# Second layer: the value product turned, with the value weight applied at the end of each block

## The chip, the cores and the metric

The kernel runs on one core of one Trainium2 chip. The metric is the device time of one execution in microseconds (us). TensorE is called PE below, VectorE DVE, ScalarE ACT, GpSimd POOL, and SyncE, which issues the DMAs, SP. Each engine works through its own queue in order and waits on semaphores for the others.

## The reference

Two attention layers over 4096 nodes with 256 features, each followed by a residual addition and a layer norm:

```python
# layer 0
local_scores = where(adj, (masked_x @ Wlq) @ (x @ Wlk).T * scale, -1e9)
max_score = maximum(max(local_scores, 1), maximum(global_scores, es))
le, ge, ee = exp(local_scores - max_score), exp(global_scores - max_score), exp(es - max_score)
denom = sum(le, -1) + ge + ee
x1 = _layernorm(x + maximum(le/denom @ (x @ Wlv + blv) + ge/denom * gV + ee/denom * eV, masked_x))
# layer 1, mask = adj.T
scores = where(mask, (x1 @ Wq.T) @ (x1 @ Wk.T).T, -1e30)
attn = where(mask, softmax(scores, 1), 0)
out = _layernorm(x1 + attn @ (x1 @ Wv.T))
```

## The kernel before

**Tiling.** Each layer has 8 blocks of 512 queries, and a block has 16 pairs. A pair is 256 keys (two groups of 128) against the block's 512 queries, and its exponentials are one tile of 128x1024. So there are 256 steps: 0 to 127 are layer 0 and 128 to 255 layer 1 (`STEPS` is 128, `TOTAL` 256). The kernel keeps fp32 accuracy by splitting each operand in a high and a low fp32r part and multiplying high x high, high x low and low x high.

**A step.** In step t, PE multiplies exponentials and values of pair t (`values_product`, L814) and then computes the scores of pair t + 20 (`scores`, 12 matmuls of 512 columns, L658 as all `split_mm` work). DVE adds the mask to the scores in PSUM and stores them in one of 20 slots (L1135), updates the running maximum (L1151) and subtracts the row maximum from pair t + 2 (L1180). ACT takes the exponential (L963) and rounds it to `probs_hi` (L913). POOL subtracts to get `probs_lo` (L606). At a block's steps 13 and 14, PE transposes the running maximum and spreads the row maxima (L793, L799).

**The value product.** The values (`x1 @ Wv.T`, with a column of ones for the denominator) are computed once per layer, stored in DRAM (`v_kept`) and loaded again for each pair into a ring of three buffers (`vring`). The exponentials are stationary, the values move with 258 or 256 columns, and queries are output rows:

```python
nc.tensor.matmul(acc[:, j, 0:W], hi, v[:, 0:W], start=first, ...)
nc.tensor.matmul(acc[:, j, 0:D], hi, v[:, W:ROW], start=False, ...)
nc.tensor.matmul(acc[:, j, 0:W], lo, v[:, 0:W], start=False, ...)
```

These are L810, L811 and L812, run for 4 query tiles and 2 key groups, so 24 matmuls a pair. After a block's last pair, ACT copies the four banks of `ps_acc` to `accs`. PE may not start the next block's sums before that.

**Between the layers.** Steps 120 to 127 have no scores, as layer 1's last keys need layer 0's last block. After step 127 comes a stretch written out by hand. It has the 16 value products of layer 1 (192 matmuls of 256 columns), the 8 remaining pairs of scores (`BETWEEN`, pairs 140 to 147), the last keys (8 transposes), and on DVE and ACT the closing of block 7 (`epilogue` steps, the layer norm). Pairs 142 and 143 need the last keys. Pairs 144 to 147 belong to block 9. The row maxima of block 8 need pair 143.

**Banks.** Scores, keys, queries and values of one kind or another go through three PSUM banks in turn. The n-th use waits until DVE has emptied use n - 3 (`free_bank`).

**The end.** The last block's sums are finished tile by tile (`last_values_products`), and DVE, POOL and ACT close each tile of 128 rows (`last_rows_of`, L1297 to L1313) while PE sums the next.

## Time and profile before

| | |
|---|---|
| time, median of 3 runs | 1644.76 us (1644.62 to 1645.39) |
| the profiled execution's own time | 1644.02 us |
| span in its trace | 1642.2 us, 1.8 us less than its time |
| PE busy | 1622.2 us, 99% |
| PE weight loads | 1470.5 us, 90% |
| DVE busy | 1211.7 us, 74% |
| ACT busy | 892.9 us, 54% |
| POOL busy | 678.5 us, 41% |

Matmuls overlap in the trace: a row's duration (0.28 us for 258 columns) is longer than the distance to the next row's start. What a matmul costs is that distance, not its duration. `probs_hi`, `probs_lo` and the scores of this kernel are shown as f32 in PE's rows. PE stands still for 20 us of the span in all. The granted clock is at its full level of 2.4 GHz except for a few us near 35 us and again at the end.

### The profile page before, as it was taken

The numbers are of one execution on the slowest core, as the hardware profiler recorded it, in microseconds if no ns is written. First come the engines' busy times: TensorE is split into PE (matmuls) and PEld (weight loads), VectorE is DVE, ScalarE is ACT, GpSimd is POOL, SyncE is SP. The second block draws the span as 40 slices with busy tenths as digits, with TensorE's granted clock in tenths as the row PEclk, the third lists the DMA queues.
The fourth block names the chain that finished last, engine by engine and source line by source line (L and its number), as shares of the span: only waits on it lengthen the run. The fifth ranks groups of instructions, "written<-read, shape, count | busy, mean of one in ns | idle before, by whom it ended". The sixth has DMA issues, their size and how long they took to land.

```text
span 1642.2 us, 25818 instructions
## 1 busy us (share of the span) xinstructions
PE 1622.2 (99%) x10388; PEld 1470.5 (90%) x10388; DVE 1211.7 (74%) x1615; ACT 892.9 (54%) x987; POOL 678.5 (41%) x316
## 2 busy tenths in 40 slices
PE   8999999999999999999999999999999999999998
PEld 7889999998999989988899898989899898989998
DVE  5777787787878778788796766766667676767983
ACT  4435455555655555556555454555555555556564
POOL 4004344444444444435343143434434344444566
PEclk9999999999999999999999999999999999999999
DMA  9445444445445454554445634343343344334344
GB/s 266 129 146 157 135 122 141 138 142 150 143 112 156 133 157 136 160 156 147 137 147 188 219 116 123 116 133 116 113 133 119 126 125 126 121 102 143 121 155 155
DMA packets 179478, 232.30 MB, mean 141 GB/s; under 512 B 75040, under 2 KB 137888, under 8 KB 179360
## 3 DMA queue, kind: packets, MB, share of 16 engines
q1 hardware_dynamic: 179360, 230.66, 46.4%
q8 instruction: 82, 1.34, 0.3%
q14 instruction: 36, 0.29, 0.1%
HBM read 183.37 MB, written 30.47 MB: 130 GB/s over the span
## 4 chain that ended last, share of the span: by engine, by line
PE 93%; DVE 3%; POOL 1%; DMA 1%; SPq 1%; issue 1%; ACT 1%; POOLq 0%; DVEq 0%; ACTq 0%
PE ps_s L658 47%; PE ps_acc L810 15%; PE ps_acc L812 14%; PE ps_acc L811 14%; PE ps_s L683 1%; POOL x_acc L641 1%; DVE run L1151 1%; PE ps_s L793 0%; SPq L453 0%; DMA xslab<-in_x_dram 0%; PE ps_s L799 0%; DVE slots L1135 0%; DMA vring<-v_kept 0%; DVE ebuf L1214 0%; DVE slots L1180 0%
## 5 line engine op out<-in xcount | busy, mean ns | idle before, releaser
L606 POOL TENSOR_TENSOR probs_lo<-slots,probs_hi 128x1024 fp32r<-128x1024 f32 x256 | 631.2, 2467 | 918.7 <-ACT probs_hi L913 918.6
L658 PE MATMUL ps_s<-q_split,keys_hi 128*128 128x512 f32 x2048 | 642.6, 395 | 2.7 <-DVE vring L1077 0.8
L810 PE MATMUL ps_acc<-vring,probs_hi 128*128 128x258 f32 x2048 | 583.3, 285 | 4.7 <-DMA vring<-v_kept 2.1
L812 PE MATMUL ps_acc<-vring,probs_lo 128*128 128x258 f32 x2048 | 580.5, 283 | 0.0
L963 ACT ACTIVATE slots<-slots 128x1024 f32<-128x1024 f32 x256 | 271.5, 1061 | 565.4 <-DVE slots L1180 565.2
L811 PE MATMUL ps_acc<-vring,probs_hi 128*128 128x256 f32 x2048 | 578.5, 282 | 0.0
L1135 DVE TENSOR_TENSOR slots<-ps_s,mask 128x512 f32<-128x512 f32 x512 | 348.7, 688 | 246.6 <-PE ps_s L658 242.6
L658 PEld LDWEIGHTS ps_s<-q_split,keys_hi 128*128 128x128 f32 x2048 | 366.9, 188 | 75.6 <-DVE q_split L1077 7.0
L658 PE MATMUL ps_s<-q_split,keys_lo 128*128 128x512 f32 x1024 | 402.8, 393 | 0.0
L810 PEld LDWEIGHTS ps_acc<-vring,probs_hi 128*128 128x128 f32 x2048 | 386.8, 189 | 15.0 <-issue 3.5
L811 PEld LDWEIGHTS ps_acc<-vring,probs_hi 128*128 128x128 f32 x2048 | 390.6, 191 | 10.4
L812 PEld LDWEIGHTS ps_acc<-vring,probs_lo 128*128 128x128 f32 x2048 | 389.1, 190 | 0.0
L1180 DVE TENSOR_TENSOR slots<-slots,ps_s 128x1024 f32<-128x1024 f32 x256 | 309.2, 1210 | 10.5 <-PE ps_s L799 9.8
L1151 DVE TENSOR_TENSOR run<-run,slots 128x1024 f32<-128x1024 f32 x224 | 302.7, 1351 | 0.9
L913 ACT ACTIVATE probs_hi<-slots 128x1024 fp32r<-128x1024 f32 x256 | 271.2, 1060 | 18.6 <-PE ps_acc L812 11.4
L913 ACT ACTIVATE mask<-adj 128x1024 bf16<-128x1024 uint8 x256 | 266.7, 1043 | 1.9 <-DMA adj<-in_adj_dram 1.9
L658 PEld LDWEIGHTS ps_s<-q_split,keys_lo 128*128 128x128 f32 x1024 | 192.3, 188 | 43.7
L1077 DVE TENSOR_TENSOR q_split<-ps_s,q_split 128x512 fp32r<-128x512 f32 x48 | 31.0, 686 | 56.7 <-ACT q_split L913 56.7
L913 ACT ACTIVATE q_split<-ps_s 128x512 fp32r<-128x512 f32 x48 | 26.2, 597 | 47.8 <-PE ps_s L683 25.7
L658 PE MATMUL ps_s<-w_v,keys_hi 128*128 128x256 f32 x256 | 48.4, 288 | 1.3 <-DVE staging L1077 0.5
L658 PEld LDWEIGHTS ps_s<-w_v,keys_hi 128*128 128x128 f32 x256 | 40.5, 193 | 3.3 <-DVE vring L1077 1.0
L913 ACT ACTIVATE vring<-ps_s 128x512 fp32r<-128x512 f32 x27 | 16.2, 599 | 44.9 <-PE ps_s L658 44.9
(122 smaller groups left out, 720.6 us busy)
## 6 DMA issues: line engine op xcount, KB each, us to landing
vring<-v_kept SPq DMA_DIRECT2D x256, 514.0 KB, 3.5
adj<-in_adj_dram SPq DMA_DIRECT2D x64, 256.0 KB, 3.9
v_kept<-vring SPq DMA_DIRECT2D x27, 514.0 KB, 3.8
rows_max<-in_L_gnn_masked_x_dram SPq DMA_DIRECT2D x16, 512.0 KB, 6.0
xslab<-in_x_dram SPq DMA_DIRECT2D x8, 512.0 KB, 7.7
e_kept<-ebuf SPq DMA_DIRECT2D x8, 512.0 KB, 3.8
ebuf<-e_kept SPq DMA_DIRECT2D x8, 512.0 KB, 5.2
x_rows<-accs SPq DMA_DIRECT2D x8, 512.0 KB, 6.7
```

What stands on the lines that cost most here:

```text
L606: nc.gpsimd.tensor_tensor(probs_lo[:, g % SLOTS], pair_slot(g), f32(probs_hi[:, g % RING]), ALU.subtract).then_inc(p_lo, 1)
L641: nc.gpsimd.tensor_tensor(x_acc[:], x_acc[:], xslab[g][:], ALU.add).then_inc(x_added, 1)
L658: last = nc.tensor.matmul(dst, lhs(i, h), rhs(j, h), start=n == 0, stop=n == len(terms) - 1)
L810: nc.tensor.matmul(acc[:, j, 0:W], hi, v[:, 0:W], start=first, stop=False, skip_group_check=True)
L811: nc.tensor.matmul(acc[:, j, 0:D], hi, v[:, W:ROW], start=False, stop=False, skip_group_check=True)
L812: return nc.tensor.matmul(acc[:, j, 0:W], lo, v[:, 0:W], start=False, stop=final, skip_group_check=True)
L913: return nc.scalar.activation(dst, src, ACT.Copy, **kw)
L963: nc.scalar.activation(pair_slot(g), pair_slot(g), ACT.Exp).then_inc(exped, 1)
L1077: return nc.vector.tensor_tensor(dst, src, f32(hi_half), ALU.subtract)
L1135: nc.vector.tensor_tensor(slots[:, g % SLOTS, par * QB:(par + 1) * QB], bank(n), mask[:, g % 2, par], ALU.add).then_inc(bank_done, 1)
L1151: nc.vector.tensor_tensor(run[:], run[:], pair_slot(g), ALU.max).then_inc(run_step, 1)
L1180: nc.vector.tensor_tensor(s, s, by, ALU.subtract).then_inc(shifted, 1)
```

## The change

In layer 1 the operands change places. The stationary operand is a 128x128 part of the raw normed rows (x1, split in high and low), the moving one is 512 exponentials, and the output has features as rows and queries as columns: two banks of 512 columns (`turned`) instead of four of 258. Blocks use the two halves of `ps_acc` in turn. Layer-normed rows sum to zero, so the kernel drops the 256th feature (its weight is subtracted from the others by POOL at the start) and puts ones in its place, which gives the denominator. At a block's end, ACT and DVE split the two banks into `q_split`, and PE multiplies them with the value weight (24 matmuls of 258 columns for 4 tiles, two tiles in each of a block's steps 17 and 18). DVE divides, adds the residual and stores a tile (`out_rows_of`) straight from the bank.

The 192 value matmuls between the layers, their splitting and their 16 stores go. The queries of block 9 move from step 122 to between the layers. In block 8 the raw rows are loaded from x1, ACT and POOL split each pair (`split_high`, `split_low`) and SP stores the split rows for the later blocks. Block 7 of layer 0 is closed by DVE alone (`close_rows`, with `weigh_ahead` in steps 125 and 126). The transposes of `Wv` move from step -19 to -16.

```diff
 def queries_at(step):
-    return block_at(step, -22) or None
+    b = block_at(step, -22)
+    return b if b and b != BLOCKS + 1 else None
+def outs_at(step):
+    for k in range(2):
+        b = block_at(step, PAIRS + 1 + k)
+        if b is not None and BLOCKS <= b < 2 * BLOCKS - 1:
+            return b, 2 * k
+    return None
...
+            def load_rows(g):
+                i, k = g % PAIRS, g % RING
+                sp.wait_ge(pv_mm, g - RING + 1)
...
+                if g < STEPS + PAIRS:
+                    sp.wait_ge(out_rows, 16 * (i // 2 + 1))
+                    src = x1[i * 2 * P:(i + 1) * 2 * P, 0:D - 1].rearrange("(two p) d -> p two d", p=P)
+                    sp.dma_start(f32(ring_rows(g))[:, :, 1, 0:D - 1], src).then_inc(in_v[k], 16)
+                else:
+                    sp.wait_ge(out_split[(STEPS + i) % RING], 16 * (i // RING + 1))
+                    sp.dma_start(f32(vring[:, k, 0:4 * D]), rows_kept[i]).then_inc(in_v[k], 16)
...
# POOL
+            def split_low(g):
+                pool.wait_ge(rows_hi, g - STEPS + 1)
+                rows = ring_rows(g)
+                nc.gpsimd.tensor_tensor(rows[:, :, 1, 0:D - 1], f32(rows)[:, :, 1, 0:D - 1],
+                                        f32(rows)[:, :, 0, 0:D - 1], ALU.subtract).then_inc(rows_lo, 1)
...
# PE
+            def turned_products(g, halves):
+                ring, b, i = g % RING, g // PAIRS, g % PAIRS
+                for par in range(2):
+                    hi = probs_hi[:, ring, par * QB:(par + 1) * QB]
+                    lo = probs_lo[:, g % SLOTS, par * QB:(par + 1) * QB]
+                    for h in halves:
+                        dst = turned(b)[:, h]
+                        for k, (part, probs) in enumerate(((0, hi), (1, hi), (0, lo))):
+                            rows = ring_rows(g)[:, par, part, h * P:(h + 1) * P]
+                            last = nc.tensor.matmul(dst, rows, probs, start=..., stop=..., skip_group_check=True)
+                return last
+            def last_turned_products():
+                for h in range(H):
+                    for g in (TOTAL - 2, TOTAL - 1):
+                        if h == 0:
+                            turned_waits(g)
+                        last = turned_products(g, (h,))
                     last.then_inc(tile_mm, 1)
+            def out_product(b, j):
...
+                if b < 2 * BLOCKS - 1:
+                    pe.wait_ge(o_lo, 2 * (b - BLOCKS) + 2)
+                else:
+                    pe.wait_ge(o_lo, 2 * (b - BLOCKS) + 2 + j // 2)
+                dst = free_bank("out", b, j)
+                split_mm(dst[:, 0:W], lambda k, h: turned_split(b)[:, k, h, j * P:(j + 1) * P],
+                         lambda k, h: w_ev[:, k, h]).then_inc(bank_mm, 1)
...
             def step(t):
-                if 0 <= t < TOTAL - 2:
+                if 0 <= t < STEPS:
                     values_product(t)
+                elif STEPS <= t < TOTAL - 2:
+                    turned_product(t)
...
+                if outs_at(t):
+                    b, tile = outs_at(t)
+                    out_product(b, tile)
+                    out_product(b, tile + 1)
...
-            for i in range(12):
-                value_products(1, i)
             scores(BETWEEN[0])
+            query_products(BLOCKS + 1)
             scores(BETWEEN[1])
             key_products(1, BLOCKS - 1)
-            value_products(1, 12)
-            value_products(1, 13)
             scores(BETWEEN[2])
             scores(BETWEEN[3])
-            value_products(1, 14)
-            value_products(1, 15)
             max_transposes(BLOCKS)
...
+            for j in range(QT):
+                out_product(2 * BLOCKS - 1, j)
...
# ACT
+            def split_high(g):
+                act.wait_ge(in_v[g % RING], 16 * (g // RING + 1))
+                rows = ring_rows(g)
+                copy(rows[:, :, 0, 0:D - 1], f32(rows)[:, :, 1, 0:D - 1]).then_inc(rows_hi, 1)
+            def turned_high(b):
+                act.wait_ge(pv_mm, PAIRS * (b + 1))
+                for h in range(H):
+                    copy(turned_split(b)[:, 0, h], turned(b)[:, h]).then_inc(o_hi, 1)
...
# DVE
+            def turned_low(b):
+                for h in range(H):
+                    dve.wait_ge(o_hi, 2 * (b - BLOCKS) + h + 1)
+                    low(turned_split(b)[:, 1, h], turned(b)[:, h], turned_split(b)[:, 0, h]).then_inc(o_lo, 1)
+            def out_rows_of(b, j):
+                n, done = banks.number("out", b, j), 2 * ((b - BLOCKS) * QT + j)
+                dve.wait_ge(bank_mm, n + 1)
+                nc.vector.tensor_scalar(den[:, 0, j:j + 1], bank(n)[:, D:D + 1], TINY, None, ALU.max).then_inc(out_taken, 1)
...
+                nc.vector.reciprocal(rden[:, j:j + 1], den[:, 0, j:j + 1]).then_inc(out_taken, 1)
...
+                nc.vector.scalar_tensor_tensor(out=accs[:, j, 0:D], in0=bank(n)[:, 0:D], scalar=rden[:, j:j + 1],
+                                               in1=tile_of(rows_max, j), op0=ALU.mult, op1=ALU.add).then_inc(bank_done, 1)
```

Three places of the instruction order follow. The first is PE's queue in a step of layer 1, for the change one that closes a block (`ps_acc` takes the value sums, `ps_s` the three banks). Before, the last two of the eight groups of three of a pair's product, and the scores behind them:

```order
4659 L810 MATMUL ps_acc<-vring,probs_hi 128x258
4660 L811 MATMUL ps_acc<-vring,probs_hi 128x256
4661 L812 MATMUL ps_acc<-vring,probs_lo 128x258
4662 L810 MATMUL ps_acc<-vring,probs_hi 128x258
4663 L811 MATMUL ps_acc<-vring,probs_hi 128x256
4664 L812 MATMUL ps_acc<-vring,probs_lo 128x258
4665 L658 MATMUL ps_s<-q_split,keys_hi 128x512 x2
```

Now the last group of three is followed by two tiles of the finished block's rows:

```order
5592 L902 MATMUL ps_acc<-probs_hi,vring 128x512 x2
5593 L902 MATMUL ps_acc<-probs_lo,vring 128x512
5594 L902 MATMUL ps_acc<-probs_hi,vring 128x512 x2
5595 L902 MATMUL ps_acc<-probs_lo,vring 128x512
5596 L730 MATMUL ps_s<-w_ev,q_split 128x258 x12
5597 L730 MATMUL ps_s<-q_split,keys_hi 128x512 x2
```

A group of three with 512 columns comes four times a pair, where one with 256 or 258 came eight times, and 12 matmuls of 258 columns stand between the product and the scores in 14 steps of the layer.

The second is DVE's queue between the layers, from the first instruction after layer 0's last sum. Before (L1077 takes a value bank, L1135 masks scores, L1242 adds the residual rows):

```order
657 L1189 TENSOR_TENSOR den<-accs,dot_exp 128x4
658 L1191 TENSOR_TENSOR den<-den,dot_exp 128x4
659 L1193 RECIPROCAL rden<-den 128x4
660 L1195 TENSOR_TENSOR dot_w<-dot_exp,rden 128x8
661 L1077 TENSOR_TENSOR vring<-ps_s,vring 128x2x256
662 L1207 SCALAR_TENSOR_TENSOR ebuf<-ebuf,dot_w,blv_bc 128x256 x4
663 L1077 TENSOR_TENSOR vring<-ps_s,vring 128x2x256
664 L1214 SCALAR_TENSOR_TENSOR ebuf<-gv_bc,dot_w,ebuf 128x256 x4
665 L1077 TENSOR_TENSOR vring<-ps_s,vring 128x2x256
666 L1221 SCALAR_TENSOR_TENSOR accs<-accs,rden,ebuf 128x256 x4
```

Now the same stretch (L1434 reads the sums from PSUM, L1268 masks scores, L1380 takes the maximum with masked_x, L1386 adds the residual rows):

```order
659 L1427 TENSOR_TENSOR den<-ps_acc,den 128x4
660 L1429 RECIPROCAL rden<-den 128x4
661 L1434 TENSOR_TENSOR accs<-ps_acc,ebuf 128x2x256 x2
662 L1439 SCALAR_TENSOR_TENSOR accs<-accs,rden,blv_bc 128x256 x4
663 L1380 TENSOR_TENSOR accs<-accs,rows_max 128x4x256
664 L1268 TENSOR_TENSOR slots<-ps_s,mask 128x512 x2
665 L1386 TENSOR_TENSOR accs<-accs,last_rows 128x4x256
666 L1394 BN_STATS stats<-accs 128x6 x4
667 L1399 BN_AGGR mean_var<-stats 128x2 x4
668 L1214 TENSOR_TENSOR q_split<-ps_s,q_split 128x512 x2
669 L1403 SCALAR_TENSOR_TENSOR shift<-mean_var,rstd 128x4
```

The value banks are gone from between the closing steps of block 7, and the first scores of the stretch and the queries of block 9 stand there instead.

The third is the end of DVE's queue, from the last subtraction of a row maximum to the first tile of output rows. Before:

```order
1128 L1297 TENSOR_SCALAR den_77<-ps_acc 128x1
1129 L1299 RECIPROCAL rden_78<-den_77 128x1
1130 L1304 SCALAR_TENSOR_TENSOR accs_61<-ps_acc,rden_78,rows_max_64 128x256
1131 L1307 BN_STATS stats_80<-accs_61 128x6
1132 L1309 BN_AGGR mean_var_81<-stats_80 128x2
```

Now:

```order
1155 L1313 TENSOR_TENSOR slots_51<-slots_51,ps_s 128x1024 x3
1156 L1214 TENSOR_TENSOR q_split_54<-ps_acc,q_split_54 128x256 x4
1157 L1367 TENSOR_SCALAR den_77<-ps_s 128x1
1158 L1369 RECIPROCAL rden_78<-den_77 128x1
1159 L1374 SCALAR_TENSOR_TENSOR accs_61<-ps_s,rden_78,rows_max_64 128x256
```

A tile's chain read `ps_acc` directly; it now stands behind the splitting of the last block's sums, whose second half waits for PE's last value matmul and for ACT, and it reads a bank of `ps_s` that PE fills after that.

## Rows read from the trace of the kernel before

**Rows 1.** The page: span and busy time, share, instructions.

```profile
span 1642.2 us, 25818 instructions
PE 1622.2 (99%) x10388; PEld 1470.5 (90%) x10388; DVE 1211.7 (74%) x1615; ACT 892.9 (54%) x987; POOL 678.5 (41%) x316
```

**Rows 2.** The page: chain that ended last; group of L810 with its idle time.

```profile
PE 93%; DVE 3%; POOL 1%; DMA 1%; SPq 1%; issue 1%; ACT 1%; POOLq 0%; DVEq 0%; ACTq 0%
...
L810 PE MATMUL ps_acc<-vring,probs_hi 128*128 128x258 f32 x2048 | 583.3, 285 | 4.7 <-DMA vring<-v_kept 2.1 <-ACT accs L913 1.4 <-POOL probs_lo L606 1.2
```

**Rows 3.** Timeline, PE, one step of layer 1 (start, length in us).

```profile
1199.97 0.63 PE L658 MATMUL ps_s<-q_split,keys_hi 128*128 128x512 f32 x2
...
1202.73 0.28 PE L810 MATMUL ps_acc<-vring,probs_hi 128*128 128x258 f32 x1
...
1205.60 0.60 PE L793 MATMUL ps_s<-ident,run_one 128*128 128x128 f32 x4
```

**Rows 4.** Timeline: POOL's pass for pair 123, then products 123, 124, 126 on PE.

```profile
867.96 2.41 POOL L606 TENSOR_TENSOR probs_lo<-slots,probs_hi 128x1024 fp32r<-128x1024 f32 x1 [4.48 <-ACT probs_hi L913]
...
870.69 0.29 PE L810 MATMUL ps_acc<-vring,probs_hi 128*128 128x258 f32 x1
...
874.14 0.36 PE L810 MATMUL ps_acc<-vring,probs_hi 128*128 128x258 f32 x1 [0.41 <-POOL probs_lo L606]
...
881.77 0.36 PE L810 MATMUL ps_acc<-vring,probs_hi 128*128 128x258 f32 x1 [0.75 <-POOL probs_lo L606]
```

**Rows 5.** Timeline, PE: the stretch between the layers begins, ends; first scores after it.

```profile
887.65 0.39 PE L658 MATMUL ps_s<-w_v,keys_hi 128*128 128x256 f32 x2
...
937.59 0.28 PE L810 MATMUL ps_acc<-vring,probs_hi 128*128 128x258 f32 x1
...
940.47 0.62 PE L658 MATMUL ps_s<-q_split,keys_hi 128*128 128x512 f32 x2
```

**Rows 6.** Timeline, DVE, closing of block 7 and masks between the layers.

```profile
894.95 1.66 DVE L1221 SCALAR_TENSOR_TENSOR accs<-accs,rden,ebuf 128x256 f32<-128x256 f32 x4
...
897.13 1.21 DVE L1236 TENSOR_TENSOR accs<-accs,rows_max 128x1024 f32<-128x1024 f32 x1
...
900.60 1.39 DVE L1250 BATCH_NORM_STATS2 stats<-accs 128x6 f32<-128x256 f32 x4
...
909.55 1.28 DVE L1135 TENSOR_TENSOR slots<-ps_s,mask 128x512 f32<-128x512 f32 x2
910.86 1.23 DVE L1151 TENSOR_TENSOR run<-run,slots 128x1024 f32<-128x1024 f32 x1
```

**Rows 7.** Timeline, POOL and ACT, the norm of block 7.

```profile
903.22 1.01 POOL L614 TENSOR_TENSOR rstd<-var_eps,minus_half 128x4 f32<-128x4 f32 x1
...
906.36 2.07 ACT L987 ACTIVATE accs<-accs,shift,rstd 128x256 f32<-128x256 f32 x4
```

**Rows 8.** The page: groups of operations that the change adds or repeats.

```profile
L1077 DVE TENSOR_TENSOR q_split<-ps_s,q_split 128x512 fp32r<-128x512 f32 x48 | 31.0, 686 | 56.7 <-ACT q_split L913 56.7
L913 ACT ACTIVATE q_split<-ps_s 128x512 fp32r<-128x512 f32 x48 | 26.2, 597 | 47.8 <-PE ps_s L683 25.7 <-PE ps_s L658 22.1
```

**Rows 9.** Timeline, the last block: PE's first and last value matmul, SP's last load.

```profile
1586.38 0.36 PE L810 MATMUL ps_acc<-vring,probs_hi 128*128 128x258 f32 x1 [0.78 <-ACT accs L913]
...
1624.22 0.33 SPq L473 DMA_DIRECT2D vring<-v_kept  x1
...
1636.49 0.28 PE L812 MATMUL ps_acc<-vring,probs_lo 128*128 128x258 f32 x1
```

**Rows 10.** Windows at the end: length, busy of PE, PEld, DVE, ACT, POOL, granted clock, DMA.

```profile
1632.00:1634.00 2.00, 2.00 (x12) 2.00 (x11) 0.87 (x5) 0.00 (x0) 0.74 (x2) 0.50 0.00 0
```

**Rows 11.** Timeline, DVE: a slow running maximum; the last two tiles' chains begin.

```profile
945.16 2.91 DVE L1151 TENSOR_TENSOR run<-run,slots 128x1024 f32<-128x1024 f32 x1
...
1635.37 0.16 DVE L1297 TENSOR_SCALAR den<-ps_acc 128x1 f32<-128x1 f32 x1
...
1637.14 0.15 DVE L1297 TENSOR_SCALAR den<-ps_acc 128x1 f32<-128x1 f32 x1
```

More of the change, by code:

```diff
@@ L159, in __init__ @@
                 self.add("edge", b, tile + 1)
+            if outs_at(step):
+                b, tile = outs_at(step)
+                self.add("out", b, tile)
+                self.add("out", b, tile + 1)
             if queries_at(step):
@@ L908, in _ @@
                 step(t)
+            for j in range(QT):
+                out_product(2 * BLOCKS - 1, j)
         @block.scalar
```

389 lines of the change are left out of this document (239 added, 150 removed).

## The prediction

> **What bounds the kernel now.** I read the busy table first: PE is busy 1622.2 of 1642.2 us, DVE 74% of them [rows 1]. The chain of waits agrees: PE makes 93% of it, and the waits of the value product's first matmul come to 4.7 us in 2048 [rows 2]. So a change gains what it takes off PE's queue, and loses what it makes PE wait. The timeline then gives the prices, as distances between starts. In a step of layer 1 the 12 score matmuls of 512 columns run from 1199.97 to 1202.73, 2.76 us, and the 24 of the value product from 1202.73 to 1205.60, 2.87 us [rows 3]; at 937.59 the same product takes 2.88 [rows 5]. That is 0.230 us for 512 columns and 0.120 us for 256 or 258. I use 2.76 and 2.88.
>
> **1. The turned product.** 12 matmuls of 128 stationary columns and 512 moving ones take the place of 24. No row shows this product. Its nearest row is the score product, equal in number, shape and type: 2.76. From below nothing in the trace is quicker for its columns; from above, it could cost as many columns as today's at today's rate. I take 2.76, so 0.12 us a pair. For the 108 steps from 128 to 235, which PE binds, that is -13.0 us. The last 20 steps are in part 5.
>
> The Trainium skill has another price: by "TensorE: Matmul & The Clock Gate", section "Back-to-back issue gap", a warm isolated matmul takes its columns at 2.4 GHz and 2.5 ns. By that rule a pair would go from 2.63 to 2.59 and save 0.04 us, 4 us in 108 steps. The trace speaks against it in size, with 0.230 and 0.120 where the rule has 0.216 and 0.110 [rows 3].
>
> **2. The output product.** A block adds 24 matmuls of 258 columns, at 0.120 us 2.88 us on PE's path. For blocks 8 to 13 that is +17.3 us. Blocks 14 and 15 are in part 5. ACT's two copies of 0.60 and DVE's two subtractions of 0.69 [rows 8] follow the block's last product in step 15, and PE needs them only after the product of step 17, some 8 us later, so they are covered. DVE then has two tiles in each of two steps, about 1 us each (a denominator, a reciprocal, one pass). With masks 1.28, a maximum of 1.23 [rows 6] and a subtraction of about 1.2 that makes 5.7 us, where PE now takes 2.76 + 1.44 + 2.76 = 6.96. The third bank from PE's next score is the first output tile, which DVE has emptied about 2 us earlier. I take no wait. In block 8, ACT gets a copy (0.6) and POOL half of a 2.4 us pass, 1.2 us, in each step [rows 4]; POOL then has 3.7 of 5.5 us. The split rows are ready nearly 3 us ahead, save for the first pairs, where under 1 us is left. I take nothing, bounded by 1 us.
>
> On the same POOL work the Trainium skill warns, in "GPSIMD Engine Reference", that POOL shares SBUF interfaces with DVE when DVE reads two SBUF operands. The trace has such a case, a running maximum of 2.91 us where 1.23 is usual [rows 11]; a step has 1.5 us of room on DVE.
>
> **3. The end of layer 0.** Taking the queries of block 9 out of step 122 looks like -2.8 us. But POOL's pass for pair 123 ends only at 867.96 + 2.41 = 870.4, where today's product of that pair begins at 870.7, behind the queries; and PE then waits for POOL again, 0.41 us at step 124 and 0.75 us at step 126 [rows 4]. So the queries cover a wait. What remains is that DVE and ACT lose the queries' splitting ahead of the last pairs: the wait at step 126 goes, -1.0 us.
>
> **4. Between the layers.** The stretch takes 937.59 - 887.65 = 49.9 us today [rows 5], of which 23.0 are the value matmuls (192 at 0.12), and these fill PE while DVE closes block 7. Without them the chain must be followed. Counted from the last product: DVE closes the denominators (0.6), adds two halves from PSUM (1.3, as the 512-column pass in [rows 8]), scales 1.66, takes the maximum 1.21 [rows 6]: 4.7. Masks 1.28, residual rows 1.2, statistics 1.39 and 0.4: 8.8. POOL's two passes 1.3, of which 1.01 is in the rows, then the norm on ACT 2.07 [rows 7]: 12.3. Transposes, two copies and two subtractions: the last keys are there at 14.7. PE's scores of pairs 142 and 143, twice 2.76: 20.3. Mask 0.7, maximum 1.23, fold 0.7: 23.0. Transposes 0.5, then four pairs of scores, 11.0, and the spreading of the maxima 0.4: **35.0 us**. PE's own work in it is 8 x 2.76 + 2.8 + 1.8 = 26.7, so 8.4 us are idle. The queries fit in at the start, where they cost nothing that the chain would not.
>
> The idle time has a price. At the end of today's trace PE stands 2.1 us for the load of a value pair [rows 2], and then 2 us run at a granted clock of 0.50, 1.2 GHz [rows 10]; in all about 3.4 us at half speed, 1.7 us lost. Here PE has two such places: before pair 142 (over 3 us with only the 8 transposes in them) and before pair 144 (2.7 us and 4 transposes). I take the loss twice, +3.4. The bounds are 0 and 5. So -49.9 + 35.0 + 3.4 = **-11.5 us**.
>
> **5. The end.** From step 236 on there are no scores. Today the last block's first product starts at 1586.4 and the sums end at 1636.8 [rows 9], with the 2.1 us of wait [rows 2] and the slow clock [rows 10] in them. After: the first product waits for POOL instead of for ACT's copy (1585.8), 14 products and 4 output tiles make 41.5 us, and PE is at the last pairs at 1627.3, as today. The last load is issued when product 252 ends, as now [rows 9], but the store of block 14 is two steps earlier and out of its way, and PE has 1.4 us of work before it needs that load instead of 0.7. I leave 0.3 us of the wait, and no slow clock. The sums end at 1633.2, 3.6 us earlier. But then comes what nothing covers: ACT's copy 0.6, half a subtraction 0.4, six matmuls 0.7, drains and semaphores 0.4, so the first tile's chain starts 2.1 us after the sums. DVE takes a tile every 1.77 us [rows 11], so the fourth starts 7.4 us after them, where today it starts 0.4 us after (1637.14 against 1636.8). That is +6.9 us, against -3.6: **+3.3 us**.
>
> **6. The start.** The transposes of Wv move behind PE's wait for POOL's sum of x. Their 0.4 us were covered by it: +0.4.
>
> **Sum.** -13.0 + 17.3 - 1.0 - 11.5 + 3.3 + 0.4 = -4.5 us on the span of 1642.2, so 1637.7, and 1639.5 with the 1.8 us around it. The profiled execution is 0.7 us under the median of 1644.76, so the forecast is **1640.3 us**.
>
> **Rivals.**
> (a) The clock stays up between the layers, as it does today where PE's waits are short. Then the 3.4 us go: 1636.9. For it speaks that each single wait in my chain is under 2.7 us and that PE has some work between them; against it the row at 0.50 after a wait of 2.1 us [rows 2, 10].
> (b) The stretch between the layers has waits that my chain doesn't have: DVE holds masks, closing steps, queries and maxima in one queue, and one pass there that POOL slows as in [rows 11] costs 1.7 us. With two or three of them, and one in the last block, +4: 1644.3.
> (c) Columns decide, not matmuls. 6144 moving columns instead of 6176 at today's rate of 2.88 us take 2.865, and the scores are quicker for a reason of their own (their operands, their banks). Then a pair saves 0.015, not 0.12, and 108 steps give back 11.4 us: 1651.7, slower. It decides as soon as the product takes over 2.83. The skill's rule of part 1 would lie between: by it the 108 steps lose 8.6 of the 13.0 us, so 1648.9. Against both speaks that the two prices of [rows 3] hold all through layer 1, in scores against the same memories.
> (d) PE waits for a bank at the block ends. If DVE reaches an output tile one pass late, PE stands for one tile's chain, 0.9 us, in each of 14 steps: +12.6, so 1652.9, slower. It decides when DVE's work in such a step passes PE's 6.96 us; by my count it is 5.7, so two slow passes would do it.
> (e) The stretch at the end is worse by the same slow clock in the output tiles. That costs little, as DVE's 1.77 us a tile is more than six matmuls at half speed (1.3); up to 1 us, inside the range.
>
> **How the numbers follow.** A measurement of this kernel tells about 0.2% from no change, 3.3 us: faster is below 1641.5, slower above 1648.0. The forecast has 0.50 with its own range of 1637 to 1643 (0.42 of it faster, 0.08 the same); (a) 0.12, faster; (b) 0.18, the same; (c) with the rule beside it 0.10 and (d) 0.10, slower. So faster 0.54, the same 0.26, slower 0.20. The range takes in the forecast, (a) and (b) and the bounds of the clock's price (0 to 5) and of the small terms, 2 us below (a): 1635 to 1648.
>
> **What would show it.** A pair's turned product at 2.76 us between starts; if it is over 2.83, part 1 is wrong. Output tiles at 1.44 us for two, with no wait behind them on PE. From layer 0's last product to layer 1's first 38 us, with 8 us of idle time on PE and two falls of the granted clock; a stretch over 42 us means that part 4 missed a wait. The product of step 126 without a wait for POOL. At the end, 9 us from the last sum to the last norm and no wait over 1 us for the last load. If the sum is right but by terms that miss in both directions, the forecast was luck, and I would say so.

## The result, and the profile after

The changed kernel takes **1650.37 us** (median of 6 runs, 1647.34 to 1652.14) where the kernel before takes 1644.60 (median of 6, 1643.10 to 1645.39): a ratio of 1.0034, 95% interval 1.0024 to 1.0044. It is slower by 5.8 us. The forecast was 1640.3, faster, with a range of 1635 to 1648. Both were wrong. The profiled execution took 1652.14 us, with a span of 1650.2, which is 8.0 us above the span of before [rows 1], so it shows some 2 us more than the medians do.

The page of the changed kernel, its span, busy times and the first group of the turned product (L902):

```profile
span 1650.2 us, 22925 instructions
PE 1616.9 (98%) x8852; PEld 1390.1 (84%) x8852; DVE 1231.0 (75%) x1660; ACT 892.0 (54%) x987; POOL 708.8 (43%) x341
...
L902 PE MATMUL ps_acc<-probs_hi,vring 128*128 128x512 f32 x1024 | 322.0, 395 | 2.3 <-DMA vring<-rows_kept 1.5
```

PE is busy 5.3 us less than in [rows 1] and has 1536 matmuls fewer, but the span is longer: 33 us of it are not PE's, where 20 were. I cut both traces at the same events and took the differences. The times in the table are starts on PE, in us.

| stretch | before | after | difference | forecast |
|---|---|---|---|---|
| start to the product of step 0 | 123.63 | 125.59 | +2.0 | +0.4 |
| steps 0 to 127, to the end of the last product | 764.0 | 764.1 | +0.1 | -1.0 |
| between the layers, to the product of step 128 | 49.94 | 41.29 | -8.6 | -11.5 |
| steps 128 to 235, to the transposes of step 236 | 638.3 | 646.5 | +8.2 | +4.3 |
| from there to the end | 66.35 | 72.75 | +6.4 | +3.3 |
| sum | 1642.2 | 1650.2 | +8.0 | -4.5 |

Every stretch is worse than forecast. Timeline of PE, three neighbouring steps of layer 1 with nothing but a product (L902) and scores (L730) in each (start, length in us), which answer to [rows 3]:

```profile
1145.94 0.63 PE L902 MATMUL ps_acc<-probs_hi,vring 128*128 128x512 f32 x2
...
1148.73 0.63 PE L730 MATMUL ps_s<-q_split,keys_hi 128*128 128x512 f32 x2
...
1151.53 0.63 PE L902 MATMUL ps_acc<-probs_hi,vring 128*128 128x512 f32 x2
...
1154.34 0.63 PE L730 MATMUL ps_s<-q_split,keys_hi 128*128 128x512 f32 x2
...
1157.14 0.63 PE L902 MATMUL ps_acc<-probs_hi,vring 128*128 128x512 f32 x2
...
1159.92 0.63 PE L730 MATMUL ps_s<-q_split,keys_hi 128*128 128x512 f32 x2
...
1162.68 0.63 PE L902 MATMUL ps_acc<-probs_hi,vring 128*128 128x512 f32 x2
```

The products take 2.79, 2.81 and 2.78 here and the scores 2.80, 2.80 and 2.76. Over layer 1 the mean product fell from 2.885 us to 2.791, but the mean scores rose from 2.758 to 2.785. A product alone is thus a bad measure. I use the **period of a whole step**, from product to product, and its mean over all steps of blocks 9 to 14 that hold only a product and scores: 5.643 us before (78 steps), 5.577 after (66 steps). The period runs in a cycle of three steps, 5.62, 5.65 and 5.66 before and 5.54, 5.59 and 5.60 after. So a price needs the mean over many steps. The buffers of `vring` and the three banks go round in three as well; which of them makes the cycle, no run here shows.

The output product (24 matmuls in two steps) takes its price and makes PE wait nowhere in these blocks. PE's waits from 935 to 1575 us are this one line (engine, operation, releaser: us in total, times, longest):

```profile
PE ps_acc L902 <- POOL vring L654: 0.3, 1, 0.3
```

Between the layers, rows of DVE, POOL and ACT (timeline), which answer to [rows 6] and [rows 7]:

```profile
900.08 1.23 DVE L1403 SCALAR_TENSOR_TENSOR shift<-mean_var,rstd 128x4 f32<-128x4 f32 x1 [0.32 <-POOL rstd L674]
...
900.01 2.51 POOL L654 TENSOR_TENSOR vring<-vring 128x510 fp32r<-128x510 f32 x2
...
901.35 2.08 ACT L1120 ACTIVATE accs<-accs,shift,rstd 128x256 f32<-128x256 f32 x4 [2.48 <-DVE shift L1403]
```

DVE's shift of 4 columns takes 1.23 us; the median of the 15 such operations is 0.154. It begins just behind the first of two passes of POOL of 1.25 us and ends as that pass ends. PE waits for what follows, and then runs slowly (timeline; then windows with length, busy time of PE, PEld, DVE, ACT and POOL, granted clock, DMA share, GB/s):

```profile
903.48 1.09 PE L755 MATMUL ps_s<-ident,accs 128*128 128x128 f32 x8 [2.60 <-ACT accs L1120]
906.14 1.22 PE L730 MATMUL ps_s<-q_split,keys_hi 128*128 128x512 f32 x2 [1.57 <-DVE keys_lo L1214]
...
917.42 0.66 PE L861 MATMUL ps_s<-ident,run_one 128*128 128x128 f32 x4 [2.77 <-DVE run_one L1287]
```

```profile
906.00:908.00 2.00, 1.86 (x4) 1.49 (x5) 1.22 (x2) 1.14 (x2) 0.00 (x0) 0.50 0.06 16
908.00:910.00 2.00, 2.00 (x6) 1.59 (x5) 0.69 (x1) 0.00 (x0) 0.00 (x0) 0.50 0.46 131
910.00:912.00 2.00, 2.00 (x6) 1.52 (x6) 0.33 (x1) 0.00 (x0) 0.00 (x0) 0.50 0.00 0
...
920.00:922.00 2.00, 2.00 (x6) 1.52 (x6) 0.69 (x1) 0.00 (x0) 0.00 (x0) 0.50 0.32 129
```

The granted clock stands at 0.50 (1.2 GHz) from about 905 to 912 and from 919 to 922, some 10 us. Pairs 142 and 143 take 8.35 us where two take 5.52 at full clock, pair 144 takes 4.41.

At the end: SP's last loads, and PE where it waits for them, for the split of the sums, and DVE's first and last row of the tail (timeline), which answer to [rows 9] and [rows 11]:

```profile
1622.00 3.10 SPq L508 DMA_DIRECT2D vring<-rows_kept  x2
1625.16 0.43 SPq L529 DMA_DIRECT2D rows_max<-x_rows  x1
1627.59 0.32 SPq L508 DMA_DIRECT2D vring<-rows_kept  x1
```

```profile
1630.89 0.73 PE L902 MATMUL ps_acc<-probs_hi,vring 128*128 128x512 f32 x2 [0.54 <-DMA vring<-rows_kept]
...
1633.52 0.73 PE L902 MATMUL ps_acc<-probs_hi,vring 128*128 128x512 f32 x2 [0.97 <-DMA vring<-rows_kept]
...
1637.58 0.39 PE L902 MATMUL ps_acc<-probs_lo,vring 128*128 128x512 f32 x1
1639.11 3.12 PE L730 MATMUL ps_s<-w_ev,q_split 128*128 128x258 f32 x24 [1.15 <-DVE q_split L1214]
```

```profile
1640.12 0.16 DVE L1367 TENSOR_SCALAR den<-ps_s 128x1 f32<-128x1 f32 x1 [0.74 <-PE ps_s L730]
...
1647.65 0.41 DVE L1494 TENSOR_SCALAR accs<-accs,mean_var,rstd 128x256 f32<-128x256 f32 x1 [0.71 <-POOL rstd L683]
```

The last two loads of split rows land about 6 us after their issue, where the page has 3.3 for this kind. Between them SP issues another load, of 512 KB. From the last sum (1637.8) to the end are 12.4 us; before it was 5.6.

### The profile page after: what moved, and what is told of

It is laid out like the page before. It is cut to its first block, busy times and chain, and to the rows that moved or that the text cites. A ratio compares the mean times of both kernels' runs of the same rounds, so it can differ in the third digit from the quotient of the medians.

```text
span 1650.2 us, 22925 instructions
## 1 busy us (share of the span) xinstructions
PE 1616.9 (98%) x8852; PEld 1390.1 (84%) x8852; DVE 1231.0 (75%) x1660; ACT 892.0 (54%) x987; POOL 708.8 (43%) x341
## 4 chain that ended last, share of the span: by engine, by line
PE 90%; DVE 4%; issue 2%; POOL 2%; ACT 1%; DMA 1%; SPq 1%; POOLq 0%; ACTq 0%; DVEq 0%
PE ps_s L730 47%; PE ps_acc L902 21%; PE ps_acc L878 7%; PE ps_acc L880 7%; PE ps_acc L879 7%; PE ps_s L755 1%; POOL x_acc L705 1%; DVE run L1284 1%; DVE slots L1268 1%; POOL probs_lo L648 1%; DVE slots L1313 1%; DMA xslab<-in_x_dram 0%; PE ps_s L861 0%; SPq L475 0%; PE ps_s L867 0%
## 5 line engine op out<-in xcount | busy, mean ns | idle before, releaser
L730 PE MATMUL ps_s<-q_split,keys_hi 128*128 128x512 f32 x2048 | 647.9, 398 | 5.8 <-DVE keys_lo L1214 2.2
L1268 DVE TENSOR_TENSOR slots<-ps_s,mask 128x512 f32<-128x512 f32 x512 | 347.9, 687 | 224.0 <-PE ps_s L730 219.7
L730 PEld LDWEIGHTS ps_s<-q_split,keys_hi 128*128 128x128 f32 x2048 | 374.5, 189 | 87.6 <-DVE q_split L1214 8.6
L730 PE MATMUL ps_s<-q_split,keys_lo 128*128 128x512 f32 x1024 | 405.3, 396 | 0.0
L902 PE MATMUL ps_acc<-probs_hi,vring 128*128 128x512 f32 x1024 | 322.0, 395 | 2.3 <-DMA vring<-rows_kept 1.5
L1284 DVE TENSOR_TENSOR run<-run,slots 128x1024 f32<-128x1024 f32 x224 | 316.4, 1412 | 0.8
L878 PE MATMUL ps_acc<-vring,probs_hi 128*128 128x258 f32 x1024 | 291.2, 284 | 4.3 <-POOL probs_lo L648 3.7
L880 PE MATMUL ps_acc<-vring,probs_lo 128*128 128x258 f32 x1024 | 290.0, 283 | 0.0
L879 PE MATMUL ps_acc<-vring,probs_hi 128*128 128x256 f32 x1024 | 289.0, 282 | 0.0
L902 PEld LDWEIGHTS ps_acc<-probs_hi,vring 128*128 128x128 f32 x1024 | 191.8, 188 | 48.9 <-DMA vring<-rows_kept 2.4
L730 PEld LDWEIGHTS ps_s<-q_split,keys_lo 128*128 128x128 f32 x1024 | 193.6, 189 | 44.7
L902 PE MATMUL ps_acc<-probs_lo,vring 128*128 128x512 f32 x512 | 202.0, 395 | 0.0
L878 PEld LDWEIGHTS ps_acc<-vring,probs_hi 128*128 128x128 f32 x1024 | 193.1, 189 | 10.0 <-issue 5.2
L879 PEld LDWEIGHTS ps_acc<-vring,probs_hi 128*128 128x128 f32 x1024 | 194.9, 190 | 5.4
L880 PEld LDWEIGHTS ps_acc<-vring,probs_lo 128*128 128x128 f32 x1024 | 194.2, 190 | 0.0
L902 PEld LDWEIGHTS ps_acc<-probs_lo,vring 128*128 128x128 f32 x512 | 96.2, 188 | 23.2
```

The costliest lines, as they stand in the source:

```text
L730: last = nc.tensor.matmul(dst, lhs(i, h), rhs(j, h), start=n == 0, stop=n == len(terms) - 1)
L880: return nc.tensor.matmul(acc[:, j, 0:W], lo, v[:, 0:W], start=False, stop=final, skip_group_check=True)
L902: last = nc.tensor.matmul(dst, rows, probs, start=i == 0 and par == 0 and k == 0, stop=i == PAIRS - 1 and par == 1 and k == 2, skip_group_ ...
L1268: nc.vector.tensor_tensor(slots[:, g % SLOTS, par * QB:(par + 1) * QB], bank(n), mask[:, g % 2, par], ALU.add).then_inc(bank_done, 1)
L1284: nc.vector.tensor_tensor(run[:], run[:], pair_slot(g), ALU.max).then_inc(run_step, 1)
```

## The experiments

Each time is a median beside runs of the kernel before on the same chip, whose own medians were 1645.0 to 1646.3. The ratio in brackets, with its 95% interval, is the recorded one over all runs; it is not exactly the quotient of the two medians. The changed kernel, run again among them (e14_again, below), gave 1650.63.

### What a pair costs

**e1_halves.** Twice the matmuls with the same columns:

```diff
-    last = nc.tensor.matmul(dst, rows, probs, start=..., stop=...)
+    for n, q in enumerate((slice(0, 2 * P), slice(2 * P, QB))):
+        last = nc.tensor.matmul(dst[:, q], rows, probs[:, q], start=..., stop=...)
```

> The changed kernel, but each of the 12 matmuls of a turned product is cut into two of 256 moving columns; same columns (6144), twice the matmuls, same result. If a matmul has a price of its own (the forecast's reason for part 1: 24 x 0.120 against 12 x 0.230), a product takes 2.87 to 2.88 us instead of the 2.79 seen in the changed kernel, and 128 of them cost 10 to 12 us: about 1661. If columns decide (rival c), the product stays at 2.79 and the time within 2 us of 1650.4.

Measured: 1652.77 us (ratio 1.0054, 1.0042 to 1.0066), 2.4 over the changed kernel. The period of a step is 5.595 (65 steps), 0.018 more for 12 more matmuls: **1.5 ns a matmul**. The first case of the expectation would have had 7 (0.08 to 0.09 by 12). The number of matmuls is thus a small part of a product's price, as rival (c) had it.

**e12_halves_q.** The same 24 matmuls, in an order in which the stationary operand changes 20 times a pair instead of 12:

```diff
-    for k, (part, probs) in enumerate(((0, hi), (1, hi), (0, lo))):
-        for n, q in enumerate((slice(0, 2 * P), slice(2 * P, QB))):
+    for n, q in enumerate((slice(0, 2 * P), slice(2 * P, QB))):
+        for k, (part, probs) in enumerate(((0, hi), (1, hi), (0, lo))):
```

> The halved turned product of the first run, with the order of its matmuls changed: first all three terms of the left 256 columns, then those of the right ones, so that no two neighbours of one half share a stationary operand but the first and the last. In the run before, pairs of a product and its scores take 5.594 us (5.553 unhalved; 5.643 in the kernel before, of which 0.015 are its 32 more columns). If the change of stationary operand between neighbours has a price, a pair takes 0.03 us longer than 5.594, and the kernel 4 us longer than 1652.8. If it has none, 5.59 and 1652.8, and what is left of the old form's price lies elsewhere.

Measured: 1655.21 us (1.0068, 1.0055 to 1.0080), 2.4 more than e1_halves; a step 5.621 (65 steps), 0.026 more. (The 5.594 and 5.553 in the expectation are from a narrower choice of steps, which the cycle of three makes unsafe.) So the order costs about 3 ns for each of the 8 changes more, and the first case of the expectation holds, though both kernels issue 24 weight loads a pair. Which part of the order costs it is not separated: in e1_halves neighbours write to the left and the right half of a bank in turn, here three in a row write to the same 256 columns. A price of that would look the same.

**e9_before_lo256.** The kernel before, its low term with 256 columns instead of 258 (this leaves that term out of the denominators):

```diff
-    return nc.tensor.matmul(acc[:, j, 0:W], lo, v[:, 0:W], start=False, ...)
+    return nc.tensor.matmul(acc[:, j, 0:D], lo, v[:, 0:D], start=False, ...)
```

> The kernel before, with the low term of the value product at 256 moving columns instead of 258 (so that term's share of the denominators is left out). 8 of 24 matmuls lose 2 columns: 16 columns a pair, by the rate of 0.45 ns a column 0.007 us a pair and 1.9 us in 256 pairs. If a width of 258 costs something for itself, beyond its columns (what could explain why the kernel before takes 2.88 us for 24 matmuls of 256 or 258 and the halved product only 2.82 for 24 of 256), half of that 0.05 us goes with it, 0.025 a pair, 6 us or more in all.

Measured: 1645.62 us against 1645.20 (1.0002, 0.9994 to 1.0010); a step 5.645 (78 steps) against 5.643. A width of 258 costs nothing of its own. Nor did the 16 columns that went give the 0.007 us of the expectation's rate; the step measured 0.002 more. Together: of the 0.066 us that a pair saves, the number of matmuls is 0.018, and the order (16 changes of the stationary operand in the old form, 12 in the new) about 0.013, an estimate from e12_halves_q. The 32 columns would be 0.015 by the expectation's rate, which e9_before_lo256 does not bear out. So 0.020 to 0.035 us, up to half of the saving, are not explained.

### What the output product costs

**e2_out_one.** One matmul instead of six for an output tile of blocks 8 to 14; the rest of the product is left out:

```diff
+    if b < 2 * BLOCKS - 1:
+        nc.tensor.matmul(dst[:, 0:W], turned_split(b)[:, 0, H - 1, ...], w_ev[:, 0, H - 1], start=True, stop=True)
+        return
```

> The changed kernel, but an output tile of blocks 8 to 14 is 1 matmul instead of 6 (the other five terms are left out of the result; banks, waits and DVE's passes stay). If the output product costs PE's time alone (part 2 of the forecast), 7 x 20 matmuls at 0.120 go: -16.7 us, so about 1633.7, and a block of layer 1 takes 93.7 us instead of 96.05. If it also makes PE wait elsewhere, or wait already for DVE's chain (rival d), the gain is under 12 us or over 20.

Measured: 1640.97 us (0.9971, 0.9962 to 0.9981), 9.4 under the changed kernel instead of 16.7. In six blocks the 120 matmuls gave 8.4 us. The two steps with output tiles take 7.0 us each in the changed kernel, here 5.8 and 6.6: in the second, DVE is the bound. PE's waits from 1000 to 1570 us and DVE's rows in one such step:

```profile
PE ps_s L730 <- DVE accs L1378: 1.5, 6, 0.3
PE ps_s L943 <- DVE slots L1272: 0.7, 1, 0.7
```

```profile
1034.61 3.10 DVE L1288 TENSOR_TENSOR run<-run,slots 128x1024 f32<-128x1024 f32 x1
1037.63 1.27 DVE L1272 TENSOR_TENSOR slots<-ps_s,mask 128x512 f32<-128x512 f32 x2
1038.83 1.21 DVE L1317 TENSOR_TENSOR slots<-slots,ps_s 128x1024 f32<-128x1024 f32 x1
```

The running maximum of 3.10 us (1.22 is usual) is a slow pass as in [rows 11]. So, as an estimate, DVE's 6.6 us stood close under PE's 7.0: rival (d) did not happen, by 0.4 us in every second of these steps.

### Between the layers

**e3_warm.** Matmuls that nobody reads, in PE's idle places:

```diff
+    pe.wait_ge(acc_out, 2 * BLOCKS)
+    keep_warm(8)
     key_products(1, BLOCKS - 1)
+    keep_warm(4)
     scores(BETWEEN[2])
     scores(BETWEEN[3])
+    keep_warm(8)
     max_transposes(BLOCKS)
```

> The changed kernel with 20 matmuls of 512 columns put into PE's idle places between the layers (8 ahead of the transposes of the last keys, 4 behind them, 8 ahead of the transposes of the maxima), into a free bank that nobody reads. If the fallen clock costs what the trace of the changed kernel shows (pairs 142 to 144 take 12.6 us instead of 8.3), the granted clock stays at 1.00 there and the stretch from the last product of layer 0 to the first of layer 1 takes 37 us instead of 41.3: -4, so about 1646.4. If the clock is not the cost but the chain over DVE, ACT and POOL is, these pairs run at full speed and PE then waits longer for DVE: less than 1 us gained.

Measured: 1646.42 us (1.0007, 0.9998 to 1.0016), 4.0 under the changed kernel. The granted clock stays at 1.00 (windows of e3_warm):

```profile
906.00:908.00 2.00, 2.00 (x11) 1.63 (x10) 0.79 (x2) 0.00 (x0) 0.00 (x0) 1.00 0.43 123
908.00:910.00 2.00, 2.00 (x11) 1.63 (x10) 1.97 (x3) 1.06 (x1) 0.00 (x0) 1.00 0.03 8
```

From layer 0's last product to the maxima of block 9 it takes 116.0 us instead of 120.3. So the clock's price was 4.3 us in the first profile, not the 3.4 of the forecast. It differs between executions: e1_halves, which leaves this stretch alone and has the same waits of 2.6, 1.6 and 2.8 us in it, takes 119.2, and e14_again 120.0. By these the price is 3.2 to 4.3; the medians give 4.0.

**e5_shift.** POOL's split passes behind the shift:

```diff
     inverse_std(BLOCKS - 1)
+    pool.wait_ge(shift_set, BLOCKS)
     split_low(STEPS)
```

> The changed kernel, but POOL's first two subtractions of split rows begin only when DVE has the shift of block 7. If it is POOL's pass that stretches DVE's operation of 128x4 (1.23 us at 900.08, where such an operation takes 0.15 to 0.2 elsewhere), the shift takes 0.2, ACT's norm starts 1.0 earlier and all that follows too: about 1649.4. If the operation is slow for itself, nothing changes (1650.4); if POOL's later passes come late for product 128, it could be slower by up to 1 us, but they have 25 us of room.

Measured: 1648.53 us (1.0020, 1.0012 to 1.0029). The shift takes 0.16 (timeline of e5_shift: DVE, then POOL, which now waits for it):

```profile
899.58 0.16 DVE L1404 SCALAR_TENSOR_TENSOR shift<-mean_var,rstd 128x4 f32<-128x4 f32 x1 [0.31 <-POOL rstd L674]
...
899.83 3.55 POOL L654 TENSOR_TENSOR vring<-vring 128x510 fp32r<-128x510 f32 x2 [0.28 <-DVE shift L1404]
```

The stretch to the maxima of block 9 is 118.2 us, 2.1 shorter than in the first profile. Of this, 1.1 is the shift: PE stands 1.5 us for ACT's norm instead of 2.6. The other 1.0 is less time at half clock; as e1_halves had as much less with its waits unchanged, this part can be chance.

The Trainium skill ("GPSIMD Engine Reference", section "Specifications") has POOL's SBUF interfaces shared with VectorE, with contention where DVE reads two SBUF operands or is in a 2-port mode. That agrees with these rows, and they are sharper: an operation of four columns is not slowed in proportion, it stands until POOL's pass is over. In the same trace DVE's copy of row maxima (128x512, one SBUF operand) takes 2.5 us instead of 0.43 when it starts within a pass of POOL, while its mask, which reads PSUM, takes 0.69 within such a pass as without one.

**e8_queries.** The queries of block 9 back in step 122:

```diff
-    return b if b and b != BLOCKS + 1 else None
+    return b or None
...
-            query_products(BLOCKS + 1)
```

> The changed kernel with one part undone: the queries of block 9 are back in step 122 of layer 0. The forecast has this at +1.0 (part 3) at the end of layer 0, and nothing in the gap between the layers, where they filled idle time. By the trace of the changed kernel part 3 gave 0.0, since the wait for POOL stayed; then layer 0 ends at the same distance from its start as now (764.1 us from the first product to the last), and the time changes only by what the emptier gap does to the clock: PE idle 2.8 us more there, so the clock falls earlier and 1 to 2 us are lost, about 1652.

Measured: 1651.38 us (1.0042, 1.0030 to 1.0054). Layer 0 takes 764.1 us with them and without: part 3 was worth nothing. PE's wait for ACT's norm grows from 2.6 to 6.7 us, yet the stretch is only 0.4 us longer (120.7 to 120.3), and the time is higher by 1.0, about what two medians differ by chance. The 0.4 is less than executions of this stretch differ (119.2 to 120.8). That the emptier gap costs 1 to 2 us is not shown.

### The end

**e6_load** and **e7_before_load.** The load of the last block's residual rows, earlier (step 244 in the changed kernel, 248 in the kernel before):

```diff
-    b = BLOCKS - 1 if t == STEPS - 8 else block_at(t, PAIRS - 4)
-    if b is not None and t != STEPS - 4:
+    b = {STEPS - 8: BLOCKS - 1, TOTAL - 12: 2 * BLOCKS - 1}.get(t, block_at(t, PAIRS - 4))
+    if b is not None and t not in (STEPS - 4, TOTAL - 4):
```

> The changed kernel with the load of the last block's residual rows (rows_max, 512 KB) issued in step 244 instead of step 252, so that it no longer shares the DMA engines with the last two loads of split rows. If that sharing is why these two land about 6 us after their issue (3.3 is usual), the two waits of the last products (0.5 and 1.0 us) go, the loads land in 3.3, and the time from the transposes of step 236 to the end falls from 72.7 by 1 to 2 us. If the ring of three buffers is the cause (the loads are issued too late), the waits stay.

> The kernel before with the same shift of that load (to step 248). Its wait for the last value rows is 2.1 us, and 1.7 us are lost behind it at half clock. If the same sharing is the cause there, both go and the time falls by 2 to 4 us, to about 1641.5; the kernel before then has no fall of the clock at its end. If not, it stays at 1644.6.

Measured: e6_load 1649.60 us (1.0033, 1.0020 to 1.0046), e7_before_load **1642.39** against 1645.20 (0.9983, 0.9975 to 0.9992). In e6_load no wait for these loads is left, and step 236 to the end takes 70.7 us instead of 72.7. In the time it is only 0.8 us, within chance: four other variants that left this load where it was (e1, e2, e3 and e5) show no such wait in their profiles either. There the same three loads were under way together but landed after 3.8 to 5.5 us; in e8, e12 and e14 PE waited 0.4 to 1.4. So the delay differs between executions. In the kernel before it costs more, since its wait of 2.1 us also brought the clock down [rows 2, 10]. There a store of 512 KB (block 14's rows) is under way too, and in e7_before_load the last load still takes 4.1 us beside it and PE waits 0.6. The window of [rows 10] in e7_before_load:

```profile
1632.00:1634.00 2.00, 2.00 (x19) 2.00 (x19) 1.82 (x7) 0.00 (x0) 0.74 (x2) 1.00 0.00 0
```

### Put together

**e10_three** has e3_warm, e5_shift and e6_load in one kernel.

> The changed kernel with three edits of earlier runs together: the 20 matmuls that keep the clock up between the layers, POOL's first split passes behind the shift, and the earlier load of the last block's rows. Alone they measured 1646.4, 1648.5 and 1649.6 where the changed kernel has 1650.4. If the first two gain from different things (clock and chain), the stretch from layer 0's last product to the transposes of the maxima of block 9 goes from 120.3 (116.0 with the matmuls alone, 118.2 with the shift alone) to 115.0, since the shift itself gives 1.0 and the rest of its 2.1 was the clock; the time is about 1644.6. If they add in full, 113.9 and 1643.6.

Measured: 1645.15 us (1.0003, 0.9994 to 1.0012). The stretch to the maxima of block 9 is 115.0 us, as the first reading has it: the shift gives 1.0, and the clock is gained only once.

**e11_five** adds finer waits for the last output tiles, POOL for their norms, and another order at the start (of these edits the one on POOL is shown):

```diff
+    nc.gpsimd.tensor_scalar(accs[:, j, 0:D], accs[:, j, 0:D], mean_var[:, j, 0:1], rstd[:, j:j + 1],
+                            ALU.subtract, ALU.mult).then_inc(tile_out, 1)
```

> The three edits of the run above and two more. At the end: an output tile waits for each of its operands only where it uses it, and POOL instead of DVE normalises the first three tiles, so DVE takes a tile every 1.4 us instead of 1.77; the last sum is then followed by 10.6 us instead of 12.3. At the start: DVE splits the edge weights ahead of the second layer's value weight, so that PE's wait of 0.2 to 0.3 us for them goes. About 1642.7, which would be below the kernel before (1645.2). If POOL's pass of 256 columns is slower than a tile of DVE, or holds DVE up by the port (as in the shift), the tail gains nothing: 1644.5.

Measured: 1644.63 us (1.0000, 0.9991 to 1.0009): the tail gained nothing, from the last sum to the end it takes 0.8 us more than in e10_three. POOL became its bound (timeline of e11_five, POOL, then DVE's last norm, which stands 3.05 us for POOL):

```profile
1636.95 1.22 POOL L727 TENSOR_SCALAR accs<-accs,mean_var,rstd 128x256 f32<-128x256 f32 x1
1638.14 0.19 POOL L679 TENSOR_TENSOR var_eps<-mean_var,eps 128x1 f32<-128x1 f32 x1
1638.41 0.55 POOL L683 TENSOR_TENSOR rstd<-var_eps,minus_half 128x1 f32<-128x1 f32 x1
...
1641.18 0.41 DVE L1519 TENSOR_SCALAR accs<-accs,mean_var,rstd 128x256 f32<-128x256 f32 x1 [3.05 <-POOL rstd L683]
```

**e13_best** is the same with POOL on the first tile only (`if j == 0`), DVE on the other three.

> The five edits with the one that failed mended: POOL normalises the first of the last four tiles only (its pass of 256 columns takes 1.22 us, and three of them make 2.12 us a tile on POOL against 1.44 on DVE), DVE the other three. The fourth tile's statistics then come 0.8 later and its norm 1.3 to 1.7 earlier than in the run of five: about 1643.1, faster than the kernel before by 0.1%. If DVE's norms and POOL's chain get in each other's way, 1644.6 as before.

Measured: **1643.76** us against 1646.29 (0.9989, 0.9981 to 0.9998). The turned kernel with its costs mended is faster than the kernel before by 0.1%. That is at the edge of what is shown: the interval ends at 0.9998, and the kernel before had its highest median in this group (1646.29, in the others 1645.0 to 1645.3). The kernel before with one load moved (e7_before_load) gains 0.2%, and needs no turned product. The two intervals overlap, so which is the better is not settled.

**e14_again** is the changed kernel once more.

> The changed kernel as it is, once more, for a second profile and more runs. The first profile (span 1650.2) was at the upper end of its runs: it had 1.5 us of waits for the last loads, which only part of the profiles of its variants show. If those are chance, this one has a time from the transposes of step 236 to the end of 70.5 to 71.5 instead of 72.7, and the same 567.5 from the maxima of block 9 to those of block 15. The median should be 1649 to 1651.

Measured: 1650.63 us (1.0032, 1.0020 to 1.0044). Its first product stands at 124.8 us. All profiles of kernels with the changed start have it between 124.3 and 127.0, the three of the kernel before and its variants between 123.6 and 125.5: about +1 for the start, though the two ranges overlap, and the rest of the first profile's +2.0 is chance. Steps 0 to 127 take 764.1 again, and blocks 9 to 15 567.5, as in every variant that leaves them alone. The end takes 72.7 again, with the waits for the loads (1.4 us); the expectation, if they are chance, was 70.5 to 71.5. Both profiles of this kernel have them, four of its six variants with this load in its place do not.

## Why the prediction was wrong

**The sum failed in part 1, the turned product: mis-sized.** The forecast had 0.12 us a pair and -13.0 us; the step's period shows 0.066, so -7.1 in 108 steps. The step that failed is "That is 0.230 us for 512 columns and 0.120 us for 256 or 258". It divided the interval of one product by its matmuls, laid it beside the interval of the scores, and gave the turned product the whole difference. The runs showed three things in its place. The turned product takes 2.79 us, not 2.76. The scores beside it take 0.027 more than before. And the number of matmuls, by which the forecast explained the difference, is worth 1.5 ns each where its prices had made it about 9 (0.12 less 0.015 for the columns, by 12). Why the scores take longer is not shown. In one step of three they take 2.76 behind the turned product too, so the shape of their neighbour alone does not decide it.

The forecast had named a product of over 2.83 as the sign that part 1 is wrong. That sign did not come, since it looked at the product alone. The Trainium skill has an issue gap of 2.5 ns ("TensorE: Matmul & The Clock Gate", "Back-to-back issue gap"), and I dismissed it because its absolute times (0.216 and 0.110) did not fit. As a difference it came nearer than the forecast: by that rule a pair saves 0.04, measured are 0.066, of which the number of matmuls is 0.018 where the rule has 0.030. Rival (c) was right that a matmul costs little by itself, but its saving of 0.015 a pair is four times too small. That the time fell between the rule's 1648.9 and the rival's 1651.7 is luck: with part 1 at its measured size and all else as forecast it would be 1646.2.

**Part 2, the output product: right.** 1.42 us for each of two steps, 17.1 us in six blocks, against 17.3. No bank wait came. That DVE had room was right by less than I thought: about 6.6 of 7.0 us in the second step, where I counted 5.7.

**Not in the forecast:** the kernel before waits 1.7 us for the joined maximum at step 236, and this wait goes, since its steps are longer. -7.1 + 17.1 + 0.35 (one wait for a split pass) - 1.7 is +8.6, against +8.2 measured and +4.3 forecast.

**Part 3, the end of layer 0: wrong.** "The wait at step 126 goes" failed: it is 0.75 us as before [rows 4]. The queries' splitting was not the cause. DVE and POOL in the changed kernel:

```profile
873.70 2.33 DVE L1403 SCALAR_TENSOR_TENSOR shift<-mean_var,rstd 128x4 f32<-128x4 f32 x1 [3.24 <-POOL rstd L674]
...
873.63 4.75 POOL L648 TENSOR_TENSOR probs_lo<-slots,probs_hi 128x1024 fp32r<-128x1024 f32 x2
...
883.79 0.36 PE L878 MATMUL ps_acc<-vring,probs_hi 128*128 128x258 f32 x1 [0.75 <-POOL probs_lo L648]
```

Freed of the queries, DVE starts the shift earlier, but it stands until POOL's first pass ends at 876.0. Counted from the layer's first product, that is the same moment as before (750.4 us). The chain goes on from there: the next pair's subtraction on DVE, its exponential on ACT, then ACT's norm of 2.07 us ahead of the rounding, POOL's pass, and PE's wait. e8_queries shows that undoing the part changes nothing.

**Part 4, between the layers: the mechanism right, two sizes wrong.** Forecast 38.4, measured 41.3. The runs split it: with clock and shift mended (e10_three) the stretch is 5.3 us shorter, so 36.0, against the forecast chain's 35.0. The clock cost 4.3 in this profile instead of 3.4. The shift's 1.1 was missing, though [rows 11] had the same effect and rival (b) named it. The last 1.0 lies on the chain itself: in e10_three the last keys are there 15.5 us after the last product where I had 14.7, and the maxima are transposed at 24.0 where I had 23.0. PE's two waits of 1.1 us at the start of the stretch, for a bank and for the queries' split, are covered by that chain.

**Part 5, the end: the tail right, the sums wrong.** The tail grew by 6.8 us, as forecast (6.9). The sums should have ended 3.6 us earlier relative to step 236, and ended 0.4 earlier: waits for the last two loads of 1.5 us where I left 0.3, 0.5 for slower pairs, and two waits of 0.5 behind step 236; 0.5 stays open. The loads are late where three of 512 KB are under way together; this stood in the trace of before, and I read it as a load issued too late. Moving one of them away settles it for the kernel before (e7_before_load), not for the changed one, where the gain is within chance.

**Part 6, the start:** +0.4 against about +1 over all profiles, +2.0 in the first.

In all, from -4.5 to +8.0 are 12.5 us: 3.9 in steps 128 to 235 (5.9 in the pairs, less the wait that went), 2.9 between the layers, 3.1 at the end, 1.6 at the start and 1.1 in layer 0, to rounding. The miss in the pairs is the largest, and alone it turns the sign of the sum. But alone it would have left the time inside the range, at 1646.2; to pass 1648 it took the misses between the layers and at the end as well.

## What to carry to other kernels

Price a change of matmul shape by the period of a whole step, or by one run that halves the shape at equal columns, and not by the interval of one group beside its neighbour; here it was wrong by nearly a factor of two. An idle stretch on PE can cost twice, by its length and by the clock behind it, as the waits of 2.1 to 2.8 us did here, and cheap matmuls into a free bank gave the second part back. Before trading PE's work for a new product, look at the waits that stand there anyway: moving one load by four steps gained 0.2% in the kernel before, the change with its costs mended 0.1%.

## What the runs showed of the hardware

- A matmul more, at equal columns, costs 1.5 ns (e1_halves). Eight changes more of the stationary operand between neighbours, which also change the order in which halves of a bank are written, cost 26 ns (e12_halves_q).
- PE's period of a step of equal work runs in a cycle of three steps, 5.54, 5.59 and 5.60 us in the changed kernel.
- A DVE operation of 128x4 with its operands in SBUF takes 0.15 us alone and up to 2.37 when it starts within a pass of POOL: it ends when that pass ends. DVE's masks, which read PSUM, take 0.69 us either way.
- 20 unread matmuls of 512 columns in three idle places kept the granted clock at 1.00 through a stretch that otherwise had about 10 us at 0.50, and took 3.2 to 4.3 us off it.
- Loads of 512 KB that take 3.3 us land after 4 to 7 when three are under way together.
- POOL needs 1.22 us to normalise 128x256, DVE 0.38.
